# The causal mask of the attention maxima moves into the stacks' rows; probabilities get a second buffer; a new hand-written order

## The chip, the cores and the metric

One core of one Trainium2 chip. The metric is the device time of one execution in microseconds (us), lower is better; shown are the median and the spread of several runs. A step below is one layer for one sequence; there are 64.

## The reference, cut to what matters

The input has 16 sequences of 512 rows of 128. It is normalised and modulated, goes through four transformer layers, and then through a mixture of eight experts. What the change touches is the attention of the four layers:

```python
dist = pos[None, :] - pos[:, None]
alibi = get_alibi_slopes(num_heads)[:, None, None] * dist[None]
causal = jnp.where(dist > 0, -jnp.inf, 0.0)
mask = causal[None] + alibi                       # 16 heads, 512 x 512
scores = jnp.einsum('bhqd,bhkd->bhqk', q, k) / math.sqrt(HD)   # HD = 8
attn = jax.nn.softmax(scores + mask[None], axis=-1)
out = jnp.einsum('bhqk,bhkd->bhqd', attn, v)
```

Each layer is then x + attention(layernorm(x)) and x + ffn(layernorm(x)), with an FFN of width 512 and a gelu.

## The kernel before, in words

Three programs run one after the other: the modulation, the transformer (`transformer_program`, L126 on) and the experts. The transformer takes 64 steps, layer by layer and within a layer sequence by sequence (NSTEP = NB * L). The five engines' work in it is written out by hand as five lists (L80 to L106). `run` (L241) walks a list once per iteration; an item `head:off` works on step iteration + off, so one iteration mixes work of steps from it - 2 to it + 4. Semaphores join the lists; an engine works off its own list strictly in order.

Scores are computed twice, each time from stacks in bf16 that hold q and k split into three parts, so that the product is good to float32. `QS` and `KS` (L149) have two halves of 64 partitions: the even heads in the lower, the odd ones in the upper. Rows 0 to 47 of a half are the parts, 48 to 50 the alibi terms, 51 and 52 the row maxima (against ones in the keys' stack), and 53 to 63 "steps" that keep later keys' scores in the exponentials from growing too far.

- The maxima (`maxima_pair`, L357; items M0 to M21): per octet of heads (4 pairs, `o`) and block of 128 queries `i`, products of 51 rows with the keys 0 to (i + 1) * 128, for the lower and the upper half in turn, into two banks. `GROUPS` (L51) says which pairs share a bank: all four for block 0, two for block 1, one each for blocks 2 and 3. Then each bank gets a mask product (L373) on the 128 diagonal columns of each head in it, which puts large negative numbers on the later keys. VectorE takes the negated maximum of every bank (L536, items R0 to R43), splits the result in two bf16 parts (`nm`, L542 and L544), TensorE transposes them (`mT`), VectorE copies them out (`mc`), and four DMAs on the SP queue write them as rows into the queries' stack (`maxin`, L290 to L295).
- The scores for the exponentials (`scores_for_exp`, L325; items E0 to E23): keys in the partitions, 64 rows with the maxima among them, block of keys `j` against the queries from j * 128 on. The blocks 0 and 1 take one pair of heads to a tile, 2 and 3 two. ScalarE takes the exponential (L446, items X), three banks deep, into `PT` (L156), which has one slot per block j; it waits until the weighted sum of four tiles before is done (L440). GpSimd sets the later keys of the diagonal blocks to zero (`mask`, L614), then TensorE adds up the weighted values (`PV`, L353).
- The rest of a step: ln1T, q, k, v, oT, onT, proj, ln2T, f1_0 to f1_3, f2_0 to f2_3 on TensorE, with copies, gelus and statistics on the other engines. All items of TensorE other than E and PV share four banks in turn with the maxima (`work_bank`, L224).
- The stacks are refilled per octet by 12 DMAs from DRAM (`refill`, L303 to L311), once the last exponentials' scores of two steps before are done; M0 and M11 wait for them (L360, L361). The SP queue's list (L105) has wof, xln and refill0 at its start, behind xout of the iteration before, which waits for `xo3` and so for f2_3.

At the stage's start GpSimd fills `steps` (L598 to L606), the SP queue then issues 26 DMAs of constants (L255 to L266), then the first x_ln.

## Time and profile before

| | |
|---|---|
| median of 3 runs | 3295.85 us (3295.51 to 3295.91) |
| the profiled execution | 3296.68 us, its span 3295.0 us |
| TensorE busy | 3060.1 us (93%) |
| VectorE busy | 2627.5 us (80%) |
| ScalarE busy | 2408.5 us (73%) |
| GpSimd busy | 1699.6 us (52%) |
| DMA | 303.01 MB, one hardware queue |

The span is from the first to the last instruction of the profile. An engine counts as busy while any instruction of the program runs on it; matmuls overlap, and their ends are modelled, so the distance between their starts says more than their durations. The modulation ends at some 77 us, the transformer fills its pipeline until some 300 us and empties it by some 2740 us; the experts take the rest.

### The profile page before, as it was taken

The numbers are of one execution on the slowest core, as the hardware profiler recorded it, in microseconds if no ns is written. First come the engines' busy times: TensorE is split into PE (matmuls) and PEld (weight loads), VectorE is DVE, ScalarE is ACT, GpSimd is POOL, SyncE is SP. The second block draws the span as 40 slices with busy tenths as digits, with TensorE's granted clock in tenths as the row PEclk, the third lists the DMA queues.
The fourth block names the chain that finished last, engine by engine and source line by source line (L and its number), as shares of the span: only waits on it lengthen the run. The fifth ranks groups of instructions, "written<-read, shape, count | busy, mean of one in ns | idle before, by whom it ended". The sixth has DMA issues, their size and how long they took to land. (4 is left out here: it accounts for less than half of the span.)

```text
span 3295.0 us, 84463 instructions
## 1 busy us (share of the span) xinstructions
PE 3060.1 (93%) x27396; PEld 1587.8 (48%) x27396; DVE 2627.5 (80%) x7097; ACT 2408.5 (73%) x4721; POOL 1699.6 (52%) x3097
## 2 busy tenths in 40 slices
PE   0289999999999999999999999999999985999999
PEld 0034444444444444444444444444444443777776
DVE  6278888888888888888888888888888843677776
ACT  0158888888888888888888888888888872333333
POOL 4346666666666666666666666666666541011010
PEclk9999999999999999999999999999999997999999
DMA  4323444444443344444444444344443312011110
GB/s 133 81 74 95 117 111 109 103 110 106 103 110 106 103 113 112 110 109 103 106 108 105 103 107 109 103 107 115 110 111 103 97 46 63 27 38 34 30 38 11
DMA packets 280569, 303.01 MB, mean 92 GB/s; under 512 B 46330, under 2 KB 242562, under 8 KB 280082
## 3 DMA queue, kind: packets, MB, share of 16 engines
q1 hardware_dynamic: 280170, 298.00, 34.7%
q8 instruction: 212, 3.47, 0.4%
q14 instruction: 187, 1.53, 0.2%
HBM read 219.49 MB, written 75.55 MB: 90 GB/s over the span
## 5 line engine op out<-in xcount | busy, mean ns | idle before, releaser
L536 DVE TENSOR_REDUCE nmax<-work 128x1 f32<-128x384 f32 (+3 forms) x2816 | 1646.1, 636 | 233.1 <-PE work L373 213.0
L446 ACT ACTIVATE probsT<-scoresT 128x512 f32<-128x512 f32 (+2 forms) x3072 | 1452.5, 529 | 302.3 <-PE scoresT L337 272.3
L353 PE MATMUL pv<-probsT,v_padded 128*32 128x512 f32 (+3 forms) x8192 | 739.9, 445 | 0.1
L614 POOL TENSOR_SCALAR_AFFINE_SELECT probsT<-probsT 128x512 f32<-128x512 f32 x1024 | 640.7, 626 | 0.0
L612 POOL TENSOR_TENSOR words<-words 1x1 f32<-1x1 f32 x1024 | 187.3, 183 | 727.3 <-ACT probsT L446 712.4
L337 PE MATMUL scoresT<-q_stack,k_stack 64*128 64x512 bf16 (+3 forms) x4096 | 539.7, 301 | 7.1 <-ACT probsT L446 6.7
L368 PE MATMUL work<-k_stack,q_stack 51*128 51x128 bf16 (+3 forms) x4096 | 513.2, 304 | 35.0 <-DVE nmax L536 22.6
L337 PEld LDWEIGHTS scoresT<-q_stack,k_stack 64*128 64x128 bf16 x4096 | 176.0, 94 | 417.6 <-ACT probsT L446 275.2
L368 PEld LDWEIGHTS work<-k_stack,q_stack 51*128 51x128 bf16 x4096 | 173.5, 94 | 391.3 <-issue 184.3
L373 PE MATMUL work<-k_mask,q_mask 64*128 64x128 bf16 (+2 forms) x2816 | 351.4, 244 | 0.0
L426 PE MATMUL work<-w_of,hT 128*128 128x128 f32 x2048 | 288.9, 284 | 2.6 <-ACT hT L499 1.3
L948 PEld LDWEIGHTS expert_ps<-w_e,hidden 128*128 128x128 f32 x2048 | 242.7, 192 | 70.9 <-ACT hidden L1028 32.4
L353 PEld LDWEIGHTS pv<-probsT,v_padded 128*32 128x32 f32 x8192 | 176.5, 108 | 204.3 <-issue 152.2
L426 PEld LDWEIGHTS work<-w_of,hT 128*128 128x128 f32 x2048 | 247.6, 191 | 47.3 <-issue 19.3
L1028 ACT ACTIVATE hidden<-hidden_ps,b_e 128x512 f32<-128x512 f32 x256 | 159.3, 681 | 149.7 <-PE hidden_ps L940 149.7
L421 PE MATMUL work<-xnT,w_of 128*128 128x512 f32 x512 | 256.0, 634 | 1.9 <-ACT xnT L493 1.9
L948 PE MATMUL expert_ps<-w_e,hidden 128*128 128x128 f32 x2048 | 250.6, 277 | 4.8 <-ACT hidden L1028 3.5
L940 PE MATMUL hidden_ps<-h2T,w_e 128*128 128x512 f32 x512 | 242.8, 602 | 0.0
L1186 POOL TENSOR_TENSOR rs_e<-mv_e,nhalf_e 128x4 f32<-128x4 f32 x16 | 18.0, 1123 | 392.7 <-DVE mv_e L1048 392.7
L625 POOL TENSOR_SCALAR xh<-x_ln,mv,rs 128x128 f32<-128x128 f32 x256 | 201.2, 787 | 0.0
L1152 DVE SCALAR_TENSOR_TENSOR acc<-expert_ps,gates,acc 128x128 f32<-128x128 f32 x448 | 126.0, 344 | 91.0 <-PE expert_ps L948 86.9
L499 ACT ACTIVATE hT<-work,w_of 128x512 f32<-128x512 f32 x256 | 162.3, 686 | 11.3 <-PE work L421 6.7
(134 smaller groups left out, 3665.2 us busy)
## 6 DMA issues: line engine op xcount, KB each, us to landing
parts_dram<-parts SPq DMA_DIRECT2D x128, 384.0 KB, 3.3
w_of<-wof_dram SPq DMA_DIRECT2D x64, 707.0 KB, 4.4
q_stack<-parts_dram SPq DMA_DIRECT2D x256, 96.0 KB
k_stack<-parts_dram SPq DMA_DIRECT2D x256, 96.0 KB
x_ln<-residual_stream SPq DMA_DIRECT2D x64, 256.0 KB, 5.6
q_stack<-parts_dram SPq DMA_DIRECT2D x256, 64.0 KB
k_stack<-parts_dram SPq DMA_DIRECT2D x256, 64.0 KB
x_res<-residual_stream SPq DMA_DIRECT2D x64, 256.0 KB, 5.7
```

Of the source, the lines that this page charges most:

```text
L337: last = nc.tensor.matmul(EB[(2 * t + e) % EXP_BANKS][:, c * width:(c + 1) * width], KS[p][rows, m, j * P:(j + 1) * P], QS[p][rows, m, j * ...
L353: last = nc.tensor.matmul(PV[32 * a:32 * a + 32, j * P:T], Vp[p][:, j, 4 * r + a, :], PT[:, j, a, 0:T - j * P], start=(s in (0, 12)), stop ...
L368: nc.tensor.matmul(pair[e][:, c * width:(c + 1) * width], QS[p][rows, 4 * o + m, i * P:width], KS[p][rows, 4 * o + m, 0:width], start=(c = ...
L373: nc.tensor.matmul(diagonal, q_mask[rows, :], k_mask[rows, 0:count, :], start=False, stop=True, skip_group_check=True).then_inc(score_read ...
L421: last = nc.tensor.matmul(out[:, :], wof[p][:, (2 + i) * D:(3 + i) * D], xnT2[:, :], start=True, stop=True)
L426: last = nc.tensor.matmul(out[:, 0:P], hT[:, c, i * P:(i + 1) * P], wof[p][:, (6 + c) * D:(7 + c) * D], start=(c == 0), stop=(c == 3))
L446: nc.scalar.activation(to, scores, ACT.Exp).then_inc(exp_done, 1)
L536: nc.vector.tensor_reduce(nmax[:, o, ms[0]:ms[0] + count, e, i], work_bank("M", t, n, e)[:, 0:count * width].rearrange("p (m c) -> p m c", ...
L614: nc.gpsimd.affine_select(out=blk, in_=blk, pattern=[[0, 4], [1, P]], compare_op=ALU.is_ge, fill=0.0, base=0, channel_multiplier=-1).then_ ...
L625: last = nc.gpsimd.tensor_scalar(xh1[:, i, :], x_ln[p][:, i, :], mv1[:, i, 0:1], rs1[:, i:i + 1], ALU.subtract, ALU.mult)
L940: last = nc.tensor.matmul(hp[e % 2][:, c, :], w1[:, e, c * P:(c + 1) * P], h2T[u][:, :], start=True, stop=True)
L948: last = nc.tensor.matmul(op[e % 2][:, t, :], hs[e % 2][:, c, t * P:(t + 1) * P], w2[:, e, c, :], start=(c == 0), stop=(c == EH - 1))
```

## The change

- The rows 53 to 63 of a half now carry the causal mask of a 128 x 128 diagonal block: 11 rows, each for 12 columns, with powers of two. In the queries' stack they have one content while the maxima are made (`q_rows`, written with the refill: 2 more DMAs per octet) and another for the exponentials (side 1 of `causal_T`, written by `maxin` ahead of the maxima: 2 more DMAs per octet, behind a new wait for the octet's maxima).
- Maxima: diagonal blocks are tiles of their own with 64 rows, four heads to a tile; what lies before the diagonal is in separate tiles with 51 rows. Eleven tiles per octet as before, with as many columns. The 44 mask products of a step are gone. The maxima of the two kinds go to `nmax` and `nmax_before`; `nm` first takes the minimum of the two.
- Exponentials' scores: each product wider than 128 columns becomes two, the diagonal with 64 rows and the rest with 53.
- `PT` has two slots for each block j, and the exponentials wait for the weighted sums of eight tiles before.
- New lists for all five engines. GpSimd's start fills a small table with 27 selections, and 19 DMAs of constants are issued.

```diff
+ALIBI_END = M_ROW + 3
+EXP_ROWS = ALIBI_END + 2
+CAUSAL_ROWS = HALF - EXP_ROWS
+CAUSAL_WIDTH = -(-P // CAUSAL_ROWS)
+CAUSAL_STEP = 10
+CAUSAL_SHIFT = 3
+CAUSAL_START = -55
+LATER = 17 - CAUSAL_START
+TILES = [(0, (0, 1, 2, 3), True), (1, (0, 1, 2, 3), True), (1, (0, 1, 2, 3), False), (2, (0, 1, 2, 3), True), (2, (0, 1), False), (2, (2, 3), False),
+         (3, (0, 1, 2, 3), True), (3, (0,), False), (3, (1,), False), (3, (2,), False), (3, (3,), False)]
+GROUPS = [(o, i, ms, diagonal) for o in range(2) for i, ms, diagonal in TILES]
...
-    PV8:0 M17:1 M18:1 E18:0 PV9:0 M19:1 E19:0 f1_0:-2 f1_1:-2 mT0:1 f1_2:-2 f1_3:-2 M20:1 PV10:0 PV11:0 M21:1
-    E20:0 onT:-1 f2_0:-2 E21:0 M0:2 f2_1:-2 M1:2 E22:0 proj:-1 M2:2 E23:0 PV12:0 E0:1 M3:2 PV13:0 E1:1 M4:2
-    f2_2:-2 E2:1 M5:2 PV14:0 E3:1 PV15:0 M6:2 M7:2 E4:1 PV0:1 E5:1 M8:2 oT0:0 E6:1 mT1:1 PV1:1 E7:1 M9:2 PV2:1
-    E8:1 PV3:1 M10:2 E9:1 oT1:0 ln1T:4 E10:1 v:2 E11:1 PV4:1 M11:2 E12:1 PV5:1 M12:2 E13:1 q:4 E14:1 M13:2 PV6:1
-    PV7:1 E15:1 M14:2 f2_3:-2 M15:2 E16:1 k:4 ln2T:-1 M16:2 E17:1
+    M0:2 E21:0 f2_1:-2 M1:2 E22:0 proj:-1 E23:0 M2:2 PV12:0 E0:1 M3:2 PV13:0 E1:1 M4:2 f2_2:-2 E2:1 M5:2 PV14:0
+    E3:1 PV15:0 M6:2 E4:1 M7:2 PV0:1 E5:1 M8:2 oT0:0 E6:1 mT1:1 PV1:1 E7:1 M9:2 PV2:1 PV3:1 E8:1 M10:2 ln1T:4
+    E9:1 PV4:1 M11:2 E10:1 v:2 E11:1 PV5:1 M12:2 E12:1 q:4 oT1:0 E13:1 M13:2 PV6:1 M14:2 E14:1 f2_3:-2 PV7:1
+    M15:2 E15:1 k:4 M16:2 E16:1 PV8:1 M17:2 E17:1 ln2T:-1 E18:1 M18:2 PV9:1 M19:2 E19:1 f1_0:-1 f1_1:-1 mT0:2
+    f1_2:-1 f1_3:-1 M20:2 PV10:1 PV11:1 M21:2 E20:1 f2_0:-1 onT:0
...
-    R35:1 R36:1 R37:1 R38:1 R39:1 mc0:1 sta:4 R40:1 R41:1 R42:1 R43:1 xo0:-2 R0:2 R1:2 xo1:-2 R2:2 R3:2 x:-1
-    R4:2 R5:2 R6:2 R7:2 nm1:1 R8:2 R9:2 xo2:-2 R10:2 R11:2 R12:2 R13:2 R14:2 R15:2 R16:2 R17:2 mc1:1 on0:0 R18:2
-    R19:2 R20:2 R21:2 on1:0 stb:-1 Vp:2 R22:2 R23:2 R24:2 R25:2 R26:2 R27:2 R28:2 R29:2 xo3:-2 R30:2 R31:2 nm0:2
-    R32:2 R33:2 R34:2
+    R31:1 R32:1 R33:1 R34:1 R35:1 R36:1 nm0:1 R37:1 R38:1 R39:1 mc0:1 sta:4 R40:1 R41:1 R42:1 R43:1 xo0:-2 nm1:1
+    R0:2 R1:2 xo1:-2 R2:2 R3:2 x:-1 R4:2 R5:2 R6:2 R7:2 R8:2 R9:2 xo2:-2 R10:2 R11:2 R12:2 R13:2 R14:2 R15:2
+    R16:2 R17:2 mc1:1 on0:0 R18:2 R19:2 R20:2 R21:2 stb:-1 R22:2 R23:2 Vp:2 R24:2 R25:2 on1:0 R26:2 R27:2 R28:2
+    R29:2 xo3:-2 R30:2
...
-    wof:-1 xln:4 refill0:2 wqk:4 xres:1 maxin0:1 wv:3 refill1:2 maxin1:1 pout:3 xout:-2
+    wof:-1 xln:4 refill0:2 wqk:4 maxin0:1 wv:2 refill1:2 maxin1:1 pout:3 xout:-2 xres:0
...
-        PT = sb("probsT", [P, 4, 4, T])
+        PT = [sb(f"probsT{j}", [P, 2, 4, T - j * P]) for j in range(TB)]
...
+        def causal_rows(side, count):
+            return causal_T[:, side, :, :].rearrange("r b t -> r (b t)").unsqueeze(1).to_broadcast([CAUSAL_ROWS, count, T])
...
+                    need(sp, score_ready, NSCORE * n + NSCORE // 2 * (i + 1))
+                    for e in range(2):
+                        sp.dma_start(QS[p][HALF * e + EXP_ROWS:HALF * (e + 1), 4 * i:4 * i + 4, :],
+                                     causal_rows(1, PAIRS // 2)).then_inc(max_in[i][p], 16)
...
+                        sp.dma_start(QS[p][HALF * e + ALIBI_END:HALF * (e + 1), ms, :],
+                                     q_rows[:, :].unsqueeze(1).to_broadcast([2 + CAUSAL_ROWS, PAIRS // 2, T])).then_inc(stack_in[i][p], 16)
...
-            pe.wait_ge(const_in, 16 * 26)
+            pe.wait_ge(const_in, 16 * 19)
...
+                        bank, at = EB[(2 * t + e) % EXP_BANKS], c * width
                         rows = slice(HALF * e, HALF * (e + 1))
-                        last = nc.tensor.matmul(EB[(2 * t + e) % EXP_BANKS][:, c * width:(c + 1) * width], KS[p][rows, m, j * P:(j + 1) * P],
-                                                QS[p][rows, m, j * P:T], start=True, stop=True)
+                        last = nc.tensor.matmul(bank[:, at:at + P], KS[p][rows, m, j * P:(j + 1) * P], QS[p][rows, m, j * P:(j + 1) * P],
+                                                start=True, stop=True)
+                        if width > P:
+                            rows = slice(HALF * e, HALF * e + EXP_ROWS)
+                            last = nc.tensor.matmul(bank[:, at + P:at + width], KS[p][rows, m, j * P:(j + 1) * P], QS[p][rows, m, (j + 1) * P:T],
+                                                    start=True, stop=True)
...
-                o, i, ms = GROUPS[t]
-                p, width, count = n % 2, (i + 1) * P, len(ms)
+                o, i, ms, diagonal = GROUPS[t]
+                p, count = n % 2, len(ms)
+                keys = slice(i * P, (i + 1) * P) if diagonal else slice(0, i * P)
+                width = keys.stop - keys.start
                 if t % PER_OCTET == 0:
-                    landed(pe, stack_in[o], n, 12)
+                    landed(pe, stack_in[o], n, 14)
                 for e in range(2):
                     work_bank_free(pe, "M", t, n, e)
                 pair = [work_bank("M", t, n, e) for e in range(2)]
                 for c, m in enumerate(ms):
                     for e in range(2):
-                        rows = slice(HALF * e, HALF * e + MAX_ROWS)
-                        nc.tensor.matmul(pair[e][:, c * width:(c + 1) * width], QS[p][rows, 4 * o + m, i * P:width],
-                                         KS[p][rows, 4 * o + m, 0:width], start=(c == 0), stop=False, skip_group_check=True)
-                for e in range(2):
-                    rows = slice(HALF * e, HALF * (e + 1))
-                    diagonal = pair[e][:, 0:count * width].rearrange("p (c w) -> p c w", w=width)[:, :, i * P:width]
-                    nc.tensor.matmul(diagonal, q_mask[rows, :], k_mask[rows, 0:count, :],
-                                     start=False, stop=True, skip_group_check=True).then_inc(score_ready, 1)
+                        rows = slice(HALF * e, HALF * e + (HALF if diagonal else ALIBI_END))
+                        last = nc.tensor.matmul(pair[e][:, c * width:(c + 1) * width], QS[p][rows, 4 * o + m, i * P:(i + 1) * P],
+                                                KS[p][rows, 4 * o + m, keys], start=True, stop=True)
+                        if c == count - 1:
+                            last.then_inc(score_ready, 1)
...
-                need(act, pv_done, 16 * n + 4 * r + j + 1 - 4)
+                need(act, pv_done, 16 * n + 4 * r + j + 1 - 8)
...
-                    count, width = len(ms), (i + 1) * P
+                    o, i, ms, diagonal = GROUPS[t]
+                    count, width = len(ms), P if diagonal else i * P
+                    to = nmax[:, o, ms[0]:ms[0] + count, e, i] if diagonal else nmax_before[:, o, ms[0]:ms[0] + count, e, i - 1]
                     need(dve, score_ready, NSCORE * n + 2 * t + e + 1)
-                    nc.vector.tensor_reduce(nmax[:, o, ms[0]:ms[0] + count, e, i], work_bank("M", t, n, e)[:, 0:count * width].rearrange(
...
+                    later = nmax[:, i, :, :, 1:TB].rearrange("p m e i -> p (m e) i")
+                    nc.vector.tensor_tensor(later, later, nmax_before[:, i, :, :, :].rearrange("p m e i -> p (m e) i"), ALU.min)
+                    dve.drain()
...
+            def from_column(side, c, fill):
+                nc.gpsimd.affine_select(out=causal[:, side, :], in_=causal[:, side, :], pattern=[[-1, P]], compare_op=ALU.is_ge, fill=fill,
+                                        base=c - 1, channel_multiplier=CAUSAL_WIDTH)
+
+            from_column(1, 0, 0.0)
+            for c in range(CAUSAL_WIDTH):
+                from_column(0, c, -(2.0 ** (CAUSAL_SHIFT - CAUSAL_START - CAUSAL_STEP * c)))
+                from_column(2, c, 2.0 ** (CAUSAL_START + CAUSAL_STEP * c))
+                pool.drain()
+            from_column(0, CAUSAL_WIDTH, 0.0)
+            from_column(2, CAUSAL_WIDTH, 0.0)
+            pool.drain()
+            nc.gpsimd.tensor_copy(causal_T[:, :, :, :], causal[:, :, :].unsqueeze(2).to_broadcast([CAUSAL_ROWS, 3, TB, P])).then_inc(causal_init, 1)
...
-                    blk = PT[:, i % 4, :, 0:P]
+                    blk = PT[i % 4][:, i // 4 % 2, :, 0:P]
```

## Rows read from the trace of the kernel before

**Rows 1.** The page: the span, and TensorE's busy tenths in 40 slices.

```profile
span 3295.0 us, 84463 instructions
...
PE   0289999999999999999999999999999985999999
```

**Rows 2.** Windows, the steady stretch.

```profile
core 0: us, PE busy (x) PEld busy (x) DVE busy (x) ACT busy (x) POOL busy (x), PEclk, DMA share, GB/s
400.00:2400.00 2000.00, 1989.69 (x19342) 958.52 (x19339) 1734.57 (x4298) 1762.46 (x3496) 1261.03 (x2379) 1.00 0.42 108
```

**Rows 3.** Source line 493, window 400 to 2400: count, durations in ns, first and last start.

```profile
L493 ACT ACTIVATE xnT<-work,w_of x51: 770/771/772, 408.1 to 2381.9; 128x512 f32<-128x512 f32 x51
```

**Rows 4.** Waits, window 400 to 2400: us in total, times, longest.

```profile
PE work L368 <- DMA k_stack<-parts_dram: 3.7, 6, 1.1
...
ACT probsT L446 <- PE scoresT L337: 202.7, 516, 1.4
```

**Rows 5.** Timeline of TensorE: start, us, engine, line, what, count, idle before.

```profile
1501.76 0.40 PE L368 MATMUL work<-k_stack,q_stack 51*128 51x128 bf16 x8
1502.00 0.38 PE L373 MATMUL work<-k_mask,q_mask 64*128 64x512 bf16 x2
1502.22 0.38 PE L337 MATMUL scoresT<-q_stack,k_stack 64*128 64x512 bf16 x2
...
1503.31 0.39 PE L368 MATMUL work<-k_stack,q_stack 51*128 51x256 bf16 x4
1503.54 0.28 PE L373 MATMUL work<-k_mask,q_mask 64*128 64x256 bf16 x2
1503.65 0.38 PE L337 MATMUL scoresT<-q_stack,k_stack 64*128 64x512 bf16 x2
...
1511.55 0.34 PE L368 MATMUL work<-k_stack,q_stack 51*128 51x384 bf16 x2
1511.72 0.22 PE L373 MATMUL work<-k_mask,q_mask 64*128 64x128 bf16 x2
1511.78 0.38 PE L368 MATMUL work<-k_stack,q_stack 51*128 51x512 bf16 x2
...
1512.06 0.38 PE L337 MATMUL scoresT<-q_stack,k_stack 64*128 64x512 bf16 x2
1512.37 0.85 PE L353 MATMUL pv<-probsT,v_padded 128*32 128x384 f32 x8
```

**Rows 6.** Source lines 544 and 542: count, min/median/max in ns.

```profile
L544 DVE TENSOR_TENSOR nm_parts<-nmax,nm_parts x128: 191/193/600, 175.3 to 2670.1; 128x32 bf16<-128x32 f32 x128
...
L542 DVE CAST nm_parts<-nmax x128: 181/500/1102, 175.0 to 2669.8; 128x32 bf16<-128x32 f32 x128
```

**Rows 7.** Timeline of TensorE, from M19 to f1.

```profile
1513.15 0.39 PE L368 MATMUL work<-k_stack,q_stack 51*128 51x512 bf16 x2
...
1513.74 1.99 PE L421 MATMUL work<-xnT,w_of 128*128 128x512 f32 x4
```

**Rows 8.** Timeline of VectorE, reductions.

```profile
1508.51 1.02 DVE L536 TENSOR_REDUCE nmax<-work 128x1 f32<-128x384 f32 x2
...
1511.98 3.41 DVE L536 TENSOR_REDUCE nmax<-work 128x1 f32<-128x384 f32 x6 [0.41 <-PE work L373]
```

**Rows 9.** Timeline of GpSimd and of the SP queue at the stage's start.

```profile
78.79 3.50 POOL L599 MEMSET steps<- 11x4096 bf16 x1
...
93.29 0.96 SPq L258 DMA_DIRECT2D q_stack<-qc_dram  x1
...
99.78 0.82 SPq L261 DMA_DIRECT2D q_stack<-steps  x1
```

**Rows 10.** Waits of the SP queue, TensorE at M0, and a window.

```profile
SPq L217 <- DVE xo L592: 466.4, 51, 9.4
...
1522.29 0.40 PE L368 MATMUL work<-k_stack,q_stack 51*128 51x128 bf16 x8 [1.15 <-DMA k_stack<-parts_dram]
...
1512.00:1516.00 4.00, 4.00 (x26) 1.54 (x23) 3.57 (x7) 3.73 (x7) 1.96 (x4) 1.00 0.91 264
```

More of the change, by code:

```diff
@@ L46 @@
 HALF = P // 2
-MAX_ROWS = M_ROW + 3
-STEP_ROWS = MAX_ROWS + 2
-STEPS = HALF - STEP_ROWS
-GROUPS = [(o, i, ms) for o in range(2)
-          for i, splits in ((0, [(0, 1, 2, 3)]), (1, [(0, 1), (2, 3)]), (2, [(0,), (1,), (2,), (3,)]), (3, [(0,), (1,), (2,), (3,)]))
-          for ms in splits]
+ALIBI_END = M_ROW + 3
[9 more added lines that the diff above has]
+GROUPS = [(o, i, ms, diagonal) for o in range(2) for i, ms, diagonal in TILES]
 PER_OCTET = len(GROUPS) // 2
@@ L150, in transformer_program @@
         KS = two("k_stack", [P, PAIRS, T], BF16)
-        q_mask = sb("q_mask", [P, P], BF16)
-        k_mask = sb("k_mask", [P, 4, P], BF16)
-        steps = sb("steps", [STEPS, 2, PAIRS, T], BF16)
+        causal = sb("causal", [CAUSAL_ROWS, 3, P], BF16)
+        causal_T = sb("causal_T", [CAUSAL_ROWS, 3, TB, P], BF16)
+        q_rows = sb("q_rows", [2 + CAUSAL_ROWS, T], BF16)
         Vp = two("v_padded", [P, TB, H, VOCT])
         xnT = two("xnT", [P, T])
-        PT = sb("probsT", [P, 4, 4, T])
+        PT = [sb(f"probsT{j}", [P, 2, 4, T - j * P]) for j in range(TB)]
         st1 = sb("st1", [P, TB, 6])
@@ L251, in _ @@
         def _(sp):
-            step, group = STEP_ROW - M_ROW, GROUP_ROW - M_ROW + P // 8
-            sp.wait_ge(mask_init, 1)
-            sp.wait_ge(steps_init, 2)
+            sp.wait_ge(consts_init, 1)
+            sp.wait_ge(causal_init, 1)
+            sp.dma_start(q_rows[2:2 + CAUSAL_ROWS, :], causal_T[:, 0, :, :].rearrange("r b t -> r (b t)")).then_inc(const_in, 16)
             for e in range(2):
@@ L257, in _ @@
                 for p in range(2):
[L258 to L264 removed]
+                    sp.dma_start(QS[p][top + M_ROW:top + ALIBI_END, :, :], qc_d[2:5].rearrange("r (m e) t -> e r m t", e=2)[e]).then_inc(const_in, 16)
+                    sp.dma_start(KS[p][top + M_ROW:top + ALIBI_END, :, :], kc_d[2:5].rearrange("r (m e) t -> e r m t", e=2)[e]).then_inc(const_in, 16)
+                    sp.dma_start(KS[p][top + ALIBI_END:top + EXP_ROWS, :, :], kc_d[0:2].rearrange("r (m e) t -> e r m t", e=2)[e]).then_inc(const_in, 16)
+                    sp.dma_start(KS[p][top + EXP_ROWS:top + HALF, :, :], causal_rows(2, PAIRS)).then_inc(const_in, 16)
             sp.dma_start(ident[:, :], id_d).then_inc(const_in, 16)
@@ L292, in one @@
                         for e in range(2):
-                            row, top = HALF * e + MAX_ROWS + c, 32 * c + 16 * e
+                            row, top = HALF * e + ALIBI_END + c, 32 * c + 16 * e
                             sp.dma_start(QS[p][row:row + 1, 4 * i:4 * i + 4, :].rearrange("c m (i q) -> c (m i) q", q=P),
@@ L299, in one @@
                     for g in range(2):
[L300 removed]
+                        landed(sp, stack_in[g], n - 2, 14)
                     for qk in range(2):
@@ L511, in _ @@
                 nc.vector.memset(Vp[p][:, :, :, :].rearrange("p b h c -> p (b h c)"), 0.0)
+            nc.vector.memset(q_rows[:, :], 0.0)
             dve.drain()
@@ L598, in _ @@
             nc.gpsimd.memset(word[:, :], 0.0)
-            nc.gpsimd.memset(steps[:, 0, :, :], -2.0 ** 17)
-            nc.gpsimd.memset(steps[:, 1, :, :], 1.0)
+            for side, value in ((0, -2.0 ** LATER), (1, -2.0 ** LATER), (2, 0.0)):
+                nc.gpsimd.memset(causal[:, side, :], value)
             pool.drain()
-            gap = -(-T // (STEPS + 1))
-            nc.gpsimd.affine_select(out=steps[:, 0, :, :], in_=steps[:, 0, :, :], pattern=[[0, PAIRS], [-1, T]], compare_op=ALU.is_ge, fill=0.0,
-                                    base=gap - 1, channel_multiplier=gap).then_inc(steps_init, 1)
-            nc.gpsimd.affine_select(out=steps[:, 1, :, :], in_=steps[:, 1, :, :], pattern=[[0, PAIRS], [1, T]], compare_op=ALU.is_ge, fill=0.0,
-                                    base=-gap, channel_multiplier=-gap).then_inc(steps_init, 1)
+            def from_column(side, c, fill):
[10 more added lines that the diff above has]
+            nc.gpsimd.tensor_copy(causal_T[:, :, :, :], causal[:, :, :].unsqueeze(2).to_broadcast([CAUSAL_ROWS, 3, TB, P])).then_inc(causal_init, 1)
             def one(head, i, n):
```

41 lines of the change are left out of this document (16 added, 25 removed).

## The prediction

> **What bounds the kernel now.** I read the page first: TensorE's row of the slices is at nine tenths or more from the fourth slice to the 32nd, the 64 transformer steps, and again in the experts' stage, which the change does not touch [rows 1]. Then the windows. Between 400 and 2400 us TensorE is busy for 1989.69 of 2000 us at a granted clock of 1.00; VectorE has 1734.57 and ScalarE 1762.46 [rows 2]. One line that runs once a step gives the period: 50 periods from 408.1 to 2381.9 us, 39.48 us each [rows 3]. So a step leaves TensorE idle for 10.3/50.7 = 0.20 us, and ScalarE and VectorE for about 4.7 and 5.3 us. The waits agree: TensorE's largest own one is 3.7 us in 2000, ScalarE waits 202.7 us for it [rows 4]. A microsecond taken from TensorE's stream is thus a microsecond of the step, until about 4 us are gone; one put on VectorE or ScalarE costs only where TensorE has to wait for that very piece.
>
> Last the stream itself, where the distance from one start to the next is the price of a block (the durations overlap). The two halves of the array work side by side: eight products of 128 columns, four to a half, take 1501.76 to 1502.00, 0.24 us, so a pair of 128 columns costs 0.06. A pair of 256 costs 0.11 (1503.54 to 1503.65), of 384 0.17 (1511.55 to 1511.72), of 512 0.22 (1502.00 to 1502.22) [rows 5]. Price goes with columns, 0.44 ns each. A pair of 512 ahead of another kind of product takes 0.31, not 0.22 (1512.06 to 1512.37) [rows 5]: turning the array from halves to another layout costs 0.09.
>
> **The maxima.** Per octet before, by [rows 5]: row block 0 is 0.24 + 0.22 of mask; block 1 is 2 x (0.23 + 0.11); blocks 2 and 3 are together 4 x 0.51 (1511.55 to 1512.06). Sum 0.46 + 0.68 + 2.04 = 3.18 us. After: five tiles of eight products of 128 at 0.23 to 0.24, two of four of 256 at 0.23, four pairs of 384 at 0.17: 1.18 + 0.46 + 0.68 = 2.32. The 44 mask products of a step go (22 pairs, 4096 columns to a half, 1.8 us), 48 short products come that carry no new columns. Saved: 2 x 0.86 = 1.7; by 4096 columns x 0.44 it would be 1.8. I take **-1.75 us a step**. VectorE reads as many tiles of as many columns: its row for 384 columns stays, and one for 4 x 128 stands beside those for 512 at the same price in the code's terms; I cost that at nothing.
>
> **The scores for the exponentials.** 48 of the 64 products of a step are cut in two, the diagonal 128 columns with 64 rows and the rest with 53. By columns nothing changes: 0.06 + 0.17 for 0.22, 0.06 + 0.11 for 0.17, 0.12 for 0.11. I take +0.1 for 24 pairs. The order matters more. The loop issues both pieces of the lower half before the first of the upper (lower diagonal, lower rest, upper diagonal, upper rest). If products start in program order, the upper half can't start until the lower rest has, 0.06 us after the lower diagonal. The trace before never shows two products in a row on the same half, only alternating halves, so this is an estimate from the 0.06 of a pair. The lag is carried through the following pairs and is paid once, when the array must be empty for another layout. In the new list there are 25 stretches of M and E blocks between other work; 20 of them hold a block that is cut (t mod 6 other than 5), one each. 20 x 0.06 = **+1.2 us a step**. Bounds: nothing, if the upper half may start at once; and if a short product on one half must not end ahead of the long one issued before it on the other, the lag is the long piece: 0.17 for 8 blocks, 0.11 for 8, 0.06 for 4, which is 2.5. I take 1.2, as near-simultaneous starts are all that [rows 5] need.
>
> The Trainium skill, "TensorE: Matmul & The Clock Gate", Part 3 on packing small matmuls, says that matmuls keep program order in start and also in end. By the second half of that sentence the upper bound would hold. The same page, under the back-to-back issue gap, gives about 81 ns for each matmul of 128 columns in a stream with weight loads; by it the 96 more products of 128 columns would cost 5 us a step, an estimate from that page. Against it the trace has eight such products, each with a load, in 0.24 us [rows 5].
>
> **The layout turns.** Both lists have 25 such stretches of M and E with other work between them: no term.
>
> **The minimum on VectorE.** Each `nm` gets one more operation and a drain. Nearest row: its TENSOR_TENSOR of 32 elements, 191 to 600 ns, median 193; the cast ahead of it 181 to 1102, median 500 [rows 6]. With a drain's 0.1 this is 0.3, 0.6 a step, in 5.3 us of idle time. But `nm0` also moves, from behind R31 to between R36 and R37. The four work banks go round, so f1_0 takes the one that R36 empties (M18 lower) and f1_1 the one that R37 empties (M18 upper). On TensorE from the end of M18 to f1_1: PV9 and a turn 0.09 + 0.78 (1512.37 to 1513.15), M19 0.17, E19 0.22 + 0.09, f1_0 1.0 (half of the 1.99) = 2.3 us [rows 5, 7]. On VectorE: R36 0.5, drain, minimum 0.2, drain, cast 0.5 to 0.9, drain, subtraction 0.2, R37 0.5 [rows 6, 8], drains 0.1 each: 2.2 to 2.6. Behind f1_1 on TensorE stand f1_2, f1_3 and mT0, for which `mc0` on VectorE and the gelus on ScalarE wait. I take **+0.1 us a step**, between nothing and 0.5; below nothing too, as PV9's place is chosen by the new list.
>
> **Probabilities two quads deep.** Exponentials then wait for the weighted sums of two quads back. ScalarE's wait in the steady part is for the scores alone [rows 4]; a buffer that nobody waits for is worth nothing. At most it frees the 0.2 us that TensorE idles. I take 0. It hides delays in PV, which the new list puts later.
>
> **DMAs.** Eight more a step, SBUF to SBUF, of 44 to 52 KB. Nearest row: the same kind at the start takes the queue 0.82 us each [rows 9], so 6.6 us of queue a step. The queue waits 466.4 us in 2000 for `xo` alone, 9.2 a step [rows 10], so it has the room. The added wait in `maxin` is for maxima finished before the mT that it waits for anyway; behind it stand wv, refill1, maxin1, pout and xout, and it holds none.
> The stacks are tighter. refill0 and the weights ahead of it keep the 16 DMA engines busy at 0.91 of the time from 1512 to 1516, and in this step TensorE stood 1.15 us before M0 for them; over 2000 us that was 3.7 us, 6 times [rows 4, 10]. Two more DMAs of 52 KB make refill0 0.4 us longer at that stretch's 264 GB/s, or 1.6 us by the queue's time. From f2_3, which lets the queue go on, to M0 are 28 places of the new list, 27 of the old, and the stretch is a little over 14 us in both. I take **+0.1 us a step**, between nothing and 1.3.
>
> **Start and end.** GpSimd fills `steps` from 78.79 to 93.2 us, four operations of 3.5 us on 4096 elements [rows 9], and the SP queue begins at 93.29. Now three fills and 27 selections of 128 elements and one copy of 1536. A selection is 128/4096 x 3.6 = 0.11 and some 0.1 fixed (estimate), 27 of them 5.5, drains 2, the copy 1.4: 9 us, so 5 sooner. Then 19 constant DMAs instead of 26 at 0.8 us: 5 to 6 sooner to x_ln, for which everything waits. **-11 us once**, bounds -5 and -14. The end keeps its two iterations.
>
> **Sum.** -1.75 + 0.1 + 1.2 + 0.1 + 0.1 = -0.25 us a step, x 64 = -16; -11 at the start: -27. The profiled execution took 3296.68 us (span 3295.0), so 3270; the median of the runs shown is 0.8 lower, which gives **3269 us**.
>
> **Rivals.**
> A, both halves start at once although the lower has a second piece first: the 1.2 goes, -1.45 a step, -93 - 11. For it: weight loads of both halves are seen together. Against: starts follow the program everywhere. ScalarE at 34.8 us of 38.0 would be at 92% and give some back: 3192 to 3215.
> B, slower: ends keep order as well (or the second half waits for the first). The lag is 2.5 instead of 1.2, so +1.05 a step, x 64 = 67 - 11: 3352. Its place is the cut blocks; it decides from a lag of 0.08 a stretch on, where 20 x 0.02 x 64 = 26 eats the 27. Nothing in the trace excludes it, since all its pairs are of equal length; partial forms of it end between 3290 and 3340.
> C, a new wait, of the stacks at M0: refill0 lands the full 1.6 us of queue time later. TensorE then waits 1.2 more a step: +0.85, x 64 = 54 - 11, 3339; from 0.5 on it cancels the whole. For it: 1.15 us in the step shown, at 0.91 of the engines' time. Against: most steps had no such wait, and what bounds there are bytes, of which 104 KB are 0.4 us.
> C2, the same before f1_1 for `nmax`: VectorE comes to M18 one reduction late (0.6) and meets a cast of 0.9. For it: it ended M19's reductions at 1515.39, 2.2 us after TensorE began M19 (1513.15) [rows 7, 8]. At 0.9 a step it gives +0.55 x 64 - 11, 3320.
> D, products of 128 columns cost more once they are many: each of the 48 more pairs at 0.1 instead of 0.06 gives +1.9 a step; the block of eight at 0.24 speaks against it.
>
> **How the numbers follow.** Forecast 0.51 (3250 to 3285), A 0.13, B 0.13, C 0.11, C2 0.09 (of the two half is small enough to stay below 3289), D 0.03. 0.2% of this kernel, 6.6 us, is about what a measurement can tell from no change. Faster: 0.51 + 0.13 + 0.09 = 0.73; same 0.06; slower 0.21. The range leaves out the lower half of A and most of B and D: 3200 to 3320.
>
> **What would show it.** Right: no rows of the mask product; the step's line at a period near 39.2; E blocks of 512 columns ahead of another layout at 0.37 instead of 0.31; the eight-product tiles at 0.24; x_ln's first landing some 11 us sooner. The upper half's diagonal starts 0.06 after the lower's. Wrong: a period under 38.2 (A); over 39.7 with E blocks of 0.48 (B); TensorE idle by over 0.5 us a step ahead of M0 for k_stack (C) or of f1 for `nmax` (C2). I would be wrong in kind if ScalarE ended most of TensorE's waits.

## The result, and the profile after

The changed kernel takes 3236.88 us (median of four runs, 3232.16 to 3238.83) against 3295.88 us before; the ratio is 0.9819, 95% interval 0.9802 to 0.9836. It is 59 us faster where 27 were forecast. The profiled execution has a span of 3230.4 us, 64.6 less than before, and the rows below are its own.

The page first: the span, TensorE's busy time, and its busy tenths in 40 slices.

```profile
span 3230.4 us, 91932 instructions
PE 2970.0 (92%) x30724; PEld 1641.9 (51%) x30724; DVE 2612.4 (81%) x7224; ACT 2393.7 (74%) x4721; POOL 1692.1 (52%) x3124
...
PE   0279999999999999999999999999999985999999
```

The shape is that of [rows 1]. Then the window of the steady stretch, columns as in [rows 2]:

```profile
400.00:2400.00 2000.00, 1968.19 (x22548) 1024.72 (x22540) 1764.80 (x4522) 1794.43 (x3585) 1292.12 (x2442) 1.00 0.45 120
```

TensorE is busy for 1968.2 us of 2000, so it is still what bounds the step, but it idles for 31.8 us where it idled for 10.3. A line that runs once a step (count, min/median/max in ns, first and last start) gives the period:

```profile
L481 ACT ACTIVATE xnT<-work,w_qk x52: 777/778/778, 426.9 to 2390.8; 128x512 f32<-128x512 f32 x52
```

51 periods from 426.9 to 2390.8 us are 38.51 us each, against 39.48 in [rows 3]: -0.97 us a step. Times 64 this is -62 us. Per step TensorE's busy time fell from 39.28 to 37.90 us, -1.38, and its idle time rose from 0.20 to 0.61, +0.41.

The waits of TensorE and ScalarE in the same window (us in total, times, longest), to be set beside [rows 4]:

```profile
PE work L391 <- DMA k_stack<-parts_dram: 21.7, 33, 1.5
PE work L446 <- DVE nmax_before L556: 3.7, 6, 0.8
...
PE work L441 <- DVE nmax_before L556: 1.4, 2, 0.7
...
ACT probsT L466 <- PE scoresT L358: 152.5, 488, 1.5
```

The wait for the stacks' keys is new: 21.7 us in 33 places against 3.7 in 6. That is 0.42 us a step in the profile's idle time. Measured from start to start (the last transpose of onT to M0 takes 1.00 us on average, while it takes 0.53 where nothing holds it, as from 1524.54 to 1525.07), it is 0.46. The size varies: a second execution of the same kernel, taken with the last pair of experiments, has 15.0 us in 22 places at the same period, 38.52.

The timeline of TensorE, for the prices of [rows 5]:

```profile
1502.04 0.23 PE L354 MATMUL scoresT<-q_stack,k_stack 64*128 64x128 bf16 x2
1502.10 0.28 PE L358 MATMUL scoresT<-q_stack,k_stack 53*128 53x256 bf16 x2
1502.22 0.33 PE L391 MATMUL work<-k_stack,q_stack 51*128 51x384 bf16 x2
...
1504.34 0.40 PE L391 MATMUL work<-k_stack,q_stack 64*128 64x128 bf16 x8
1504.57 0.22 PE L354 MATMUL scoresT<-q_stack,k_stack 64*128 64x128 bf16 x2
...
1507.37 0.24 PE L354 MATMUL scoresT<-q_stack,k_stack 64*128 64x128 bf16 x2
1507.42 0.34 PE L358 MATMUL scoresT<-q_stack,k_stack 53*128 53x384 bf16 x2
1507.70 1.12 PE L414 MATMUL work<-xnT,w_qk 128*128 128x512 f32 x2
```

What to see: eight products of a maxima tile take 0.23 us (1504.34 to 1504.57), with no mask product behind them. L354 is the diagonal piece and L358 the rest. In the program each block has lower diagonal, lower rest, upper diagonal, upper rest; on the chip both diagonals (x2) start together and then both rests. A cut block of 512 columns ahead of another layout takes 1507.37 to 1507.70, 0.33 us: not 0.37, and not 0.48, but the 0.31 of [rows 5] and a little.

Last, the start of the stage: GpSimd's selections (count, min/median/max in ns) and the SP queue, for [rows 9]:

```profile
L627 POOL TENSOR_SCALAR_AFFINE_SELECT causal<-causal x27: 282/282/283, 79.9 to 89.3; 11x128 bf16<-11x128 bf16 x27
...
91.26 1.01 SPq L267 DMA_DIRECT2D q_rows<-causal_T  x1
...
106.50 0.43 SPq L283 DMA_DIRECT2D x_ln<-residual_stream  x1
```

The queue begins at 91.26 instead of 93.29 and issues the first x_ln at 106.50 instead of 114.92 (the timeline of before; start times count from each span's own start). That is 8.4 us sooner: 2.0 from GpSimd and 6.4 from the shorter list of DMAs. A selection takes 0.28 us where I had 0.21, and the fills, the selections and the copy take 12.1 us (79.15 to 91.26) where I had 9.

### The profile page after: what moved, and what is told of

It is laid out like the page before. It is cut to its first block and busy times, and to the rows that moved or that the text cites. A ratio compares the mean times of both kernels' runs of the same rounds, so it can differ in the third digit from the quotient of the medians.

```text
span 3230.4 us, 91932 instructions
## 1 busy us (share of the span) xinstructions
PE 2970.0 (92%) x30724; PEld 1641.9 (51%) x30724; DVE 2612.4 (81%) x7224; ACT 2393.7 (74%) x4721; POOL 1692.1 (52%) x3124
## 5 line engine op out<-in xcount | busy, mean ns | idle before, releaser
L556 DVE TENSOR_REDUCE nmax_before<-work 128x1 f32<-128x384 f32 (+2 forms) x1792 | 1007.3, 608 | 75.4 <-PE work L391 62.9
L556 DVE TENSOR_REDUCE nmax<-work 128x4 f32<-128x512 f32 x1024 | 657.9, 684 | 63.9 <-PE work L391 56.5
L646 POOL TENSOR_SCALAR_AFFINE_SELECT probsT<-probsT 128x512 f32<-128x512 f32 x1024 | 641.1, 626 | 0.0
L391 PE MATMUL work<-k_stack,q_stack 64*128 64x128 bf16 (+3 forms) x7168 | 530.2, 244 | 61.1 <-DMA k_stack<-parts_dram 36.5
L391 PEld LDWEIGHTS work<-k_stack,q_stack 64*128 64x128 bf16 (+1 forms) x7168 | 255.3, 95 | 455.5 <-issue 178.7
L354 PE MATMUL scoresT<-q_stack,k_stack 64*128 64x128 bf16 x4096 | 396.1, 222 | 9.6 <-ACT probsT L466 9.1
L358 PE MATMUL scoresT<-q_stack,k_stack 53*128 53x384 bf16 (+2 forms) x3072 | 400.3, 272 | 0.0
L354 PEld LDWEIGHTS scoresT<-q_stack,k_stack 64*128 64x128 bf16 x4096 | 184.4, 94 | 330.4 <-ACT probsT L466 223.6
L446 PE MATMUL work<-w_of,hT 128*128 128x128 f32 x2048 | 295.5, 287 | 6.3 <-DVE nmax_before L556 3.9
L446 PEld LDWEIGHTS work<-w_of,hT 128*128 128x128 f32 x2048 | 247.6, 191 | 52.0 <-issue 37.7
L684 POOL TENSOR_TENSOR qk_rest<-qk,parts 128x512 f32<-128x512 f32 x128 | 147.8, 1154 | 100.0 <-ACT parts L495 100.0
```

Source lines behind the costliest of these rows:

```text
L354: last = nc.tensor.matmul(bank[:, at:at + P], KS[p][rows, m, j * P:(j + 1) * P], QS[p][rows, m, j * P:(j + 1) * P], start=True, stop=True)
L358: last = nc.tensor.matmul(bank[:, at + P:at + width], KS[p][rows, m, j * P:(j + 1) * P], QS[p][rows, m, (j + 1) * P:T], start=True, stop=True)
L391: last = nc.tensor.matmul(pair[e][:, c * width:(c + 1) * width], QS[p][rows, 4 * o + m, i * P:(i + 1) * P], KS[p][rows, 4 * o + m, keys], ...
L446: last = nc.tensor.matmul(out[:, 0:P], hT[:, c, i * P:(i + 1) * P], wof[p][:, (6 + c) * D:(7 + c) * D], start=(c == 0), stop=(c == 3))
L556: nc.vector.tensor_reduce(to, work_bank("M", t, n, e)[:, 0:count * width].rearrange("p (m c) -> p m c", m=count), AX.X, ALU.max, negate=Tr ...
L646: nc.gpsimd.affine_select(out=blk, in_=blk, pattern=[[0, 4], [1, P]], compare_op=ALU.is_ge, fill=0.0, base=0, channel_multiplier=-1).then_ ...
```

## The experiments

Each ran beside the kernel before on the same chip; its ratio is to those runs. Different experiments ran on different chips, so differences between them are worked out from the ratios. The periods are of the line once a step, as above, and the edits are given in short.

**Do the halves keep the program's order?** The change, with the cut products in turn:

```diff
-  for e in range(2):
-      diagonal(e); rest(e)
+  for e in range(2): diagonal(e)
+  for e in range(2): rest(e)
```

> The changed kernel, its cut scores issued half by half in turn (both diagonals, then both rests). My forecast had products start in program order, so that lower-lower-upper-upper cost 20 lags of 0.06 us a step: by it this run is 1.2 us a step faster than the changed kernel, -77 us, 3160. Rival: a product may start ahead of one of the other half that stands before it in the program; then nothing is gained, 3230 to 3240, and the starts in the timeline are those of the changed kernel.

Measured: 3238.99 us, 0.9839 (0.9821 to 0.9857), period 38.6. Nothing is gained. Its timeline is that of the changed kernel, 0.27 us for a cut block of 384 columns ahead of PV:

```profile
1500.04 0.23 PE L353 MATMUL scoresT<-q_stack,k_stack 64*128 64x128 bf16 x2
1500.11 0.28 PE L360 MATMUL scoresT<-q_stack,k_stack 53*128 53x256 bf16 x2
1500.31 1.07 PE L376 MATMUL pv<-probsT,v_padded 128*32 128x512 f32 x8
```

**What does the cut cost by itself?** The kernel before with:

```diff
-  matmul(bank[:, at:at + width], K, Q[j * P:T])
+  matmul(bank[:, at:at + P], K, Q[diagonal])
+  if width > P: matmul(bank[:, at + P:at + width], K, Q[rest])
```

> The kernel before with its scores for the exponentials cut in two (64 rows for both pieces, lower, lower, upper, upper), all else as before; the result is the reference's. With starts in program order: +0.1 and 20 lags of 0.06, +1.3 us a step, +83 us, 3379. If ends keep order too: +2.6, 3460. If the halves run by themselves: +0.1 a step or less, 3296 to 3302.

Measured: 3304.27 us, 1.0027 (1.0017 to 1.0037), +8.4 us, in the program's order lower, lower, upper, upper. A block of 512 takes 0.33 (1501.63 to 1501.96), and 49 periods are 39.58 us each:

```profile
1501.63 0.23 PE L338 MATMUL scoresT<-q_stack,k_stack 64*128 64x128 bf16 x2
1501.70 0.33 PE L341 MATMUL scoresT<-q_stack,k_stack 64*128 64x384 bf16 x2
1501.96 0.23 PE L434 MATMUL work<-identb,nm_parts 128*128 128x128 bf16 x1
```

```profile
L465 ACT ACTIVATE xnT<-work,w_qk x50: 777/778/778, 435.8 to 2375.3; 128x512 f32<-128x512 f32 x50
```

So the cut costs 0.10 us a step, as its columns say, and no lag. Together the two runs show that a product of the upper half does not wait for one of the lower half that stands before it in the program and has not started.

**Is the second buffer of probabilities used?** The changed kernel with `- 8` back at `- 4` in the exponentials' wait.

> The changed kernel with the exponentials waiting for the weighted sums of four tiles back, as before, though the second buffer is there. Theory 1, nobody uses the depth: within 3 us of the changed kernel. Theory 2, the new lists put PV later and live on it: ScalarE waits for PV and TensorE for the exponentials, over 0.3 us a step, 3255 or more.

Measured: 3238.16 us, 0.9832 (0.9816 to 0.9849), within the interval of the changed kernel. Nothing is lost without the second buffer's depth.

**What are the lists worth?** The changed kernel with the five lists of before, and the kernel before with the five new ones.

> The changed kernel with the five lists of the kernel before. Products cost the same, so by prices the step is 39.48 - 1.65 = 37.8 plus waits. Theory 1, the new lists matter little: the x_res load is no longer ahead of refill0, the wait for k_stack goes from 0.46 us a step to about 0.2, and 3220 to 3240 comes out. Theory 2, the new lists are what turns the shorter stream into time (one octet's maxima and the sums stand closer to their readers in the old ones): waits of over 1 us a step, 3270 or more.

> The kernel before (mask products, one quad of probabilities) with the five new lists. Theory 1, each set of lists fits its own tiles (VectorE's long reductions lie elsewhere): 3310 to 3350, with waits for nmax or for the exponentials. Theory 2, the new lists are better for any tiles: below 3290. Theory 3, no difference as TensorE has 39.3 us of work anyway: 3290 to 3300.

Measured: 3344.39 us, 1.0146 (1.0129 to 1.0162), and 3322.37 us, 1.009 (1.0073 to 1.0107). Each set fits its own tiles: the change without its lists is 1.5% slower than the kernel before, and the lists without the change 0.9% slower. Of the changed kernel with the old lists the period (48 in all, 40.53 us), and the wait that takes the most:

```profile
L481 ACT ACTIVATE xnT<-work,w_qk x49: 777/778/778, 432.2 to 2377.4; 128x512 f32<-128x512 f32 x49
```

```profile
PE work L391 <- DVE nmax_before L556: 69.2, 49, 2.6
```

That is 1.4 us in nearly every step, at one place: M5, whose upper bank is emptied by R8. On TensorE and on VectorE:

```profile
1513.67 0.28 PE L358 MATMUL scoresT<-q_stack,k_stack 53*128 53x256 bf16 x2
1515.17 0.39 PE L391 MATMUL work<-k_stack,q_stack 51*128 51x256 bf16 x4 [1.23 <-DVE nmax_before L556]
```

```profile
1511.28 1.29 DVE L556 TENSOR_REDUCE nmax<-work 128x4 f32<-128x512 f32 x2
1512.66 0.71 DVE L562 TENSOR_TENSOR nmax<-nmax,nmax_before 128x24 f32<-128x24 f32 x1
1513.45 0.18 DVE L565 CAST nm_parts<-nmax 128x32 bf16<-128x32 f32 x1
1513.71 0.72 DVE L567 TENSOR_TENSOR nm_parts<-nmax,nm_parts 128x32 bf16<-128x32 f32 x1
1514.35 1.28 DVE L556 TENSOR_REDUCE nmax_before<-work 128x2 f32<-128x512 f32 x2
```

VectorE has the eight reductions up to R7 all at 512 columns, and R8 to R13 as well, where before R6 to R13 were at 384. Behind R7 stands nm1 with the added minimum, L562, 0.71 us here, and the subtraction, L567, 0.72. R8 starts only at 1514.35. With the new lists in the kernel before, the waits are small ones, the largest in front of f1:

```profile
PE work L421 <- DVE nmax L536: 11.0, 18, 1.1
```

**Which of the two is it, the reductions' places or nm1?** First only the tiles' order, three of 512 columns, the four of 384, then the other four:

```diff
-TILES = [0 all d, 1 all d, 1 all, 2 all d, 2 (0, 1), 2 (2, 3), 3 all d, 3 (0), 3 (1), 3 (2), 3 (3)]
+TILES = [0 all d, 1 all d, 1 all, 3 (0), 3 (1), 3 (2), 3 (3), 2 all d, 2 (0, 1), 2 (2, 3), 3 all d]
```

> The changed kernel with the old lists, and with its eleven tiles of an octet in another order: three of 512 columns, the four of 384, then the other four of 512. VectorE then reduces the same sizes in the same places as the kernel before. Theory: the 1.8 us a step that the old lists lost came from long reductions where the old lists had short ones; TensorE's wait for nmax (69 us in 2000) falls to under 15 and the time to 3200 to 3235. Rival: the loss lies in the added minimum of nm or in the stacks' rows, which stay: 3320 to 3345.

Measured: 3310.13 us, 1.0047 (1.0029 to 1.0065): 33 us of the 108 come back by the ratios, but not as my theory had it, since the wait for nmax stays as it was, 69.0 us in 50 places. nm1 takes 2.0 us (1534.05 to 1536.00) and TensorE stands 1.15 us behind it:

```profile
1534.05 1.05 DVE L562 TENSOR_TENSOR nmax<-nmax,nmax_before 128x24 f32<-128x24 f32 x1
1535.17 0.18 DVE L565 CAST nm_parts<-nmax 128x32 bf16<-128x32 f32 x1
1535.42 0.65 DVE L567 TENSOR_TENSOR nm_parts<-nmax,nm_parts 128x32 bf16<-128x32 f32 x1
```

```profile
1536.69 0.34 PE L391 MATMUL work<-k_stack,q_stack 51*128 51x384 bf16 x2 [1.15 <-DVE nmax_before L556]
```

What the order of the tiles gives back lies elsewhere and was not traced. Then nm1 was moved, with and without the tiles:

```diff
-  R7:2 nm1:1 R8:2        ...  R43:1 xo0:-2 R0:2
+  R7:2 R8:2              ...  R43:1 xo0:-2 nm1:1 R0:2
```

> The changed kernel with the old lists, its tiles in the change's own order, and only nm1 moved from behind R7 to ahead of R0, as in the new lists. Theory: the chain of nm1 with its added minimum (2.0 us) between R7 and R8 makes TensorE wait 1.4 us a step for a bank; without it 3344 falls by 60 to 90 us, 3255 to 3285. Rival: the reductions' places cost by themselves, it stays above 3310.

> The changed kernel with the old lists, tiles in the order whose reductions match the kernel before, and nm1 moved ahead of R0. Theory: both places where the old lists lose time are mended; what is left is the shorter stream, 39.48 - 1.65 = 37.8 us and waits of 0.3: 3195 to 3235. Rival: ScalarE or the stacks hold it above 3245.

Measured: 3257.22 us, 0.9892 (0.9875 to 0.9908), with nm1 alone; 3234.33 us, 0.982 (0.9804 to 0.9836), with both. By the ratios one item moved in one list brings 84 us; with the tiles it is 107, which is all that the new lists bring. The periods are 39.07 and 38.69; the profiled execution with both was the slowest of its four, 3246.20 us. What is left to TensorE as waits with both:

```profile
PE work L391 <- DVE nmax L556: 28.5, 42, 1.0
PE work L391 <- DMA k_stack<-parts_dram: 6.2, 8, 1.5
```

**Why is nm so long in some places?** The traces show it. In the run with x_res alone moved ahead of pout, described below, GpSimd (first line) and VectorE (second line) show:

```profile
942.17 1.30 POOL L664 TENSOR_TENSOR xb<-x_res,w_of 128x512 f32<-128x512 f32 x1 [1.14 <-issue]
942.41 1.10 DVE L565 CAST nm_parts<-nmax 128x32 bf16<-128x32 f32 x1
```

The cast needs 0.18 us where GpSimd is idle. Here it starts while GpSimd works on `xb`, and ends at 943.51, 0.04 us after `xb` ends at 943.47. So it goes with nearly every operation of nm that starts during a mask (L646), `xb` (L664) or the second half of a split (L688), and in the kernel before too: all 102 casts between 400 and 2400 us start so, and end 0.03 to 0.08 us after GpSimd's operation. Beside the minimum of 1534.05 above, GpSimd has L688, 1533.90 to 1535.04. With the old lists nm1 takes 1.95 us on average behind R7 (49 steps), and 1.07 ahead of R0 (51 steps, nm1 alone moved). So its place decides not only who waits for it but also how long it is. No run moved GpSimd's work to test this.

**Whose fault is the stacks' wait?** The kernel before with two more DMAs per refill:

```diff
+  sp.dma_start(scrap[:, p, i, e, :, :], steps[:, 0, 4 * i:4 * i + 4, :]).then_inc(stack_in[i][p], 16)
```

> The kernel before with two more DMAs per refill (44 KB each, SBUF to a scrap tile, counted with the stack's). Theory: the added DMAs are what made M0 wait; its k_stack wait goes from 3.7 us to 15 to 30 us in 2000 and the time up by 10 to 30 us, 3306 to 3326. Rival: they fit in, 3293 to 3300, and the wait in the changed kernel comes from its lists.

Measured: 3327.21 us, 1.0096 (1.0079 to 1.0113), 31 us slower. The direction is the expected one, the size is just above the expected range, and less than half of it stands as a wait for k_stack:

```profile
PE work L370 <- DMA k_stack<-parts_dram: 12.1, 18, 1.6
PE work L370 <- DVE nmax L538: 11.7, 40, 1.5
```

DMAs of that kind are thus not free in a queue that has room on average; these four cost 0.38 us a step by the period (39.86). They are not the whole cause either: with all the added DMAs but the old lists the wait for k_stack is 3.5 us in 2000, and 6.2 with tiles and nm1 moved; with the new lists but without the DMAs it is 0.3. Only the two together show 21.7. Then the order of the SP queue in the changed kernel was varied. Moved down, x_res behind refill0, and refill0 at the head:

```diff
-  wof:-1 xln:4 refill0:2 wqk:4 ... pout:3 xout:-2 xres:0
+  wof:-1 xln:4 refill0:2 xres:-1 wqk:4 ... pout:3 xout:-2
```

> The changed kernel with the x_res load (256 KB) moved from ahead of wof, xln and refill0 to behind refill0. Theory: M0's wait for k_stack (0.46 us a step in TensorE's starts, 21.7 us in 2000 by the waits) is bytes ahead of it on the DMA engines; 256 KB at 264 GB/s is 1.0 us, so the wait falls under 5 us in 2000 and the time by up to 0.45 x 64 = 29 us, 3208 to 3220. Rival: the wait is the queue's issue time or the landing alone, then under 10 us. Or x_res comes late for xb and the time is back there.

> The changed kernel with refill0 at the head of the SP list, wof, xln and x_res behind it. Theory of bytes: the k_stack wait at M0 is gone, up to -29 us; the weights w_of land some 6 us later, and proj and xb wait for them if they have less slack than that; then the gain is less than in the run with x_res alone moved.

Measured: 3594.39 us, 1.0911 (1.0896 to 1.0926), and 3708.48 us, 1.1252 (1.1237 to 1.1268). The k_stack wait is gone from both, and the theory is neither shown nor refuted, since something much larger came in. Of x_res behind refill0 the waits, and the window with columns as in [rows 2]:

```profile
PE pv L374 <- POOL probsT L646: 200.7, 45, 6.5
...
POOL xb L664 <- DMA x_res<-residual_stream: 398.0, 45, 10.9
...
SPq L227 <- PE scoresT L354: 358.2, 45, 10.5
...
400.00:2400.00 2000.00, 1799.33 (x19486) 947.93 (x19484) 1521.11 (x3910) 1561.33 (x3099) 1117.73 (x2108) 0.93 0.38 104
```

refill0 itself waits on the SP queue for the scores of two steps before (358 us). x_res, put behind it, waits too, GpSimd waits for x_res with `xb`, its masks stand behind `xb`, and TensorE's PV behind the masks. I had looked at bytes and not at what is queued behind a wait. A part of the loss is the clock: in the window the granted clock is 0.93 where the changed kernel has 1.00. After TensorE stood still for 4.37 us up to 1503.86 it is 0.50, the level of 1.2 GHz, from 1504 to 1508. The period is 44.54 us, 6.03 more than the changed kernel's: 3.86 of that is idle time of TensorE and 2.17 busy time. Eight products of f2 (L446) that take 1.00 us from start to start at full clock (1523.54 to 1524.54 in the changed kernel) take 1.87 there, from 1505.20. Moved up, ahead of pout, x_res alone and x_res with x_ln:

```diff
-  wof:-1 xln:4 refill0:2 ... maxin1:1 pout:3 xout:-2 xres:0
+  wof:-1 refill0:2 ... maxin1:1 xres:0 xln:5 pout:3 xout:-2
```

> The changed kernel with the x_res load moved the other way, ahead of pout, where the SP queue stands 5.8 us a step waiting for GpSimd's parts. 256 KB leave the stretch of wof, xln and refill0, at 282 GB/s 0.9 us. Theory of bytes: the k_stack wait at M0 (21.7 us in 2000) falls to under 8 and the time by 10 to 25 us, 3212 to 3227. Rival, the queue's issue time of refill0 (7.5 us) sets the landing: one issue of 0.4 us less, 3230 to 3240.

> The changed kernel with x_res and the next step's x_ln both ahead of pout (x_ln one step further ahead). 512 KB and 0.8 us of issue leave the stretch ahead of refill0, so the k_stack wait at M0 is gone by either theory: 0.46 x 64 = up to 29 us, 3205 to 3220, unless pout, now behind two more waits, comes late for refill0 (then waits for parts_dram on the SP queue, and no gain).

Measured: 3250.32 us, 0.9862 (0.9846 to 0.9879), and 3227.52 us, 0.9788 (0.9772 to 0.9805). Of x_res alone and of both, the waits:

```profile
PE work L441 <- DVE nmax_before L556: 30.4, 32, 1.2
...
PE work L391 <- DMA k_stack<-parts_dram: 4.2, 7, 1.0
```

```profile
PE work L441 <- DVE nmax_before L556: 16.7, 20, 1.1
...
PE work L391 <- DMA k_stack<-parts_dram: 0.5, 1, 0.5
```

One transfer out of the stretch takes the k_stack wait from 21.7 to 4.2 us, 0.34 us a step. With it go 256 KB and one issue of 0.43 us, and the runs do not tell these two apart. But the wait for nmax before f1_1 grows from 1.4 to 30.4 us, and the kernel gets slower. nm0 now often runs into `xb` on GpSimd. In the changed kernel `xb` starts 1.01 us after nm0, with x_res moved 0.23 us, and with x_ln moved as well 0.62 (medians). `xb` waits for proj, which stands behind M0 in TensorE's list, so a shorter stall at M0 can bring it forward; why it comes less far forward with both moved is open. nm0 from the first start to the last end, beside the wait before f1:

| | nm0, mean us | longer than 1 us | wait before f1: us, times |
|---|---|---|---|
| the changed kernel | 0.75 | 2 of 52 | 1.4, 2 |
| the changed kernel, second execution | 0.82 | 6 of 51 | 4.1, 7 |
| x_res and x_ln moved | 1.20 | 20 of 51 | 16.7, 20 |
| x_res and x_ln moved, second execution | 1.27 | 22 of 51 | 19.6, 22 |
| x_res alone moved | 1.54 | 31 of 51 | 30.4, 32 |

**Can the place of nm0 take that wait away?** On top of the kernel with x_res and x_ln moved:

```diff
-  R33:1 R34:1 R35:1 R36:1 nm0:1 R37:1
+  R33:1 R34:1 R35:1 R36:1 R37:1 nm0:1        (later)
+  R33:1 nm0:1 R34:1 R35:1 R36:1 R37:1        (sooner)
```

> The changed kernel with x_res and x_ln ahead of pout, and nm0 behind R37 instead of behind R36, so that f1_1's bank is emptied before the chain. Theory: the wait of f1_1 (0.44 us a step in its starts, 16.7 us in 2000 by the waits) goes, mT0 comes at most 0.1 later: up to 28 us faster than the same kernel with nm0 behind R36, 3200 to 3218. Rival: mT0 is then the one that waits, 3222 to 3232.

> As the last one, but nm0 ahead of R34, at the time of ln2T on TensorE. Theory: the chain falls where TensorE needs no bank of the maxima, 3200 to 3218. Rival: M18 or M19 wait for R34 and R35 instead, 3222 to 3240.

Measured: 3236.47 us, 0.9829 (0.9812 to 0.9845), and 3261.22 us, 0.9903 (0.9887 to 0.992). Neither helps. Later, the mT (L450) waits in its stead; sooner, the maxima do, and nm0 then takes over 1 us in each of 51 steps, as its cast falls beside a mask of GpSimd (0.69 us at 828.32, the mask from 828.35 to 828.97):

```profile
PE work L450 <- DVE nmax_before L556: 14.7, 28, 1.1
```

```profile
PE work L391 <- DVE nmax L556: 50.2, 104, 0.8
```

**Is there a better version?** The changed kernel and the one with x_res and x_ln ahead of pout, side by side:

> The changed kernel itself once more, beside the next run on the same chip: 0.982 of the kernel before, 3233 to 3240.

> The changed kernel with x_res and x_ln ahead of pout, beside the changed kernel on the same chip. Theory: the k_stack wait of 0.46 us a step goes and half of it comes back ahead of f1; some 8 to 12 us faster than the changed kernel. Rival: the difference of the two earlier calls was the chip's, and the two are within 4 us.

Measured: 3235.79 us, 0.9834 (0.982 to 0.9848), and 3229.58 us, 0.9806 (0.9793 to 0.982). The second has the lower ratio here and in the first runs of the two, by 0.003, some 6 to 10 us, and the intervals just touch. It is the fastest version here, by little.

## Why the prediction was wrong, point by point

- **The bound.** Right: TensorE bounded the step before and does after, and a microsecond of its stream is one of the step where no wait comes in.
- **The maxima**, -1.75 us a step. Right as a price: tiles of eight at 0.23, no mask products. By the rows after, an octet is 5 x 0.23 + 2 x 0.23 + 4 x 0.17 = 2.29 against 3.18. From start to start, over 45 steps, the products on the stacks fell from 13.61 to 11.86 us a step, -1.75 where this and the cut give -1.65. All other products rose from 25.72 to 26.03, in small amounts at several places, for which the sum had no term; so busy time fell by 1.38 only.
- **The cut scores**, +0.1. Right: 0.10 by itself.
- **The lag of the halves**, +1.2, bounds 0 and 2.5. This is the step that failed: no lag is there, and the term should have been nothing. Rival A, with a chance of 0.13, has the mechanism that happens, though not its time (3192 to 3215) nor its period (under 38.2), since the stream got less short and the waits longer than it had them. I had taken the start order of the trace before, which only ever alternated, as a rule for a program that does not alternate. The Trainium skill's sentence on program order, in "TensorE: Matmul & The Clock Gate", Part 3, pointed the same way and further; for two different halves these runs contradict it, in start (both diagonals start ahead of the lower rest, 1502.04 and 1502.10) and in cost (no lag). The same page's 81 ns for a product of 128 columns does not hold here either: 30 ns each in a tile of eight.
- **The stacks' wait**, +0.1, bounds 0 and 1.3. Undersized: in idle time it went from 0.07 to 0.42 us a step (0.29 in the second execution), so +0.35. The mechanism was named and is rival C at under a third of its price. Neither the DMAs nor the new lists show it alone.
- **The minimum and nm0**, +0.1. As placed by the new lists the wait for nmax before f1 is 1.4 us in 2000, less than forecast. What I missed is how much hangs on the place of nm1: with the old lists the wait behind it is 1.4 us a step. I also took the spread of the cast in [rows 6] as its own, while it comes from what GpSimd does beside it.
- **The lists**, no term. Wrong as reasoning, though not in the sum: I counted layout turns and found them equal. The lists are what turns the shorter stream into time, 108 us between old and new.
- **Probabilities two quads deep**, 0. Right.
- **The start**, -11. Measured -8.4; GpSimd's part was 12.1 us instead of 9.

The sum redone: -0.25 without the lag of 1.2 is -1.45. The stream is shorter by 1.38 and not 1.65, which gives -1.18. The waits are +0.41 in all instead of the two terms of 0.1, which gives -0.97, as measured; 0.35 of them are the stacks. Times 64 and with the start it is -62 - 8 = -70, and the spans differ by 64.6: about 6 us were given back while the pipeline fills and empties, which was not looked into. What a shorter stream alone would bring, with tiles and lists untouched, is not known: the kernel before without its 44 mask products, which leaves the causal mask out of the maxima, gave no time, as 80 of its sums of exponentials (`rsum`) were not finite.

## What to carry to other kernels

An order that the trace before always shows is no rule if the program before never asked for another one: give such a case the chance of not knowing, not 0.13. In a schedule written by hand a change of tile sizes and the lists are one change; look at where each engine's long pieces fall before costing the lists at nothing, and at what is queued behind each wait before moving a transfer. A stall that is taken away moves the work of every engine against that of the others: here 17 us of wait less at M0 came with `xb` falling on nm0, and a kernel 9 to 14 us slower. Where a short VectorE operation varies in length, look at GpSimd in the same microsecond.
